# One recurrent-attention block with a feed-forward layer: a new order of the slots on all five engines

**Profile.** One profiled execution on the slowest core, in us unless ns is written; L12 is line 12 of the kernel. 1 busy time (PEld: TensorE's weight loads), 2 busy tenths in 40 slices (PEclk: granted clock), 3 DMA queues, 4 the chain that ended last, 5 costly groups with the idle time before them and its releaser, 6 DMA issues.

```text
span 663.9 us, 7839 instructions
## 1 busy us (share of the span) xinstructions
PE 510.3 (77%) x2256; PEld 330.5 (50%) x2256; DVE 548.3 (83%) x1024; ACT 337.1 (51%) x637; POOL 383.5 (58%) x181
## 2 busy tenths in 40 slices
PE   1674764569987979877987799697987796897891
PEld 0431332236654557545753576365754563475670
DVE  6899999998999799979999799979997999811101
ACT  4613222345447455475455645646556534667734
POOL 0357765776577467775586567746676656812101
PEclk9955877588989889888997989788988898798796
DMA  6554755554555364635554366436453564020000
GB/s 228 173 158 131 203 162 164 155 152 132 167 155 150 100 187 125 178 95 162 157 179 137 111 181 172 126 109 184 121 152 83 166 167 127 0 65 0 0 33 32
DMA packets 54730, 87.64 MB, mean 132 GB/s; under 512 B 5408, under 2 KB 19360, under 8 KB 54688
## 3 DMA queue, kind: packets, MB, share of 16 engines
q1 hardware_dynamic: 54112, 87.12, 45.4%
q10 hardware_dynamic: 576, 0.03, 0.1%
HBM read 78.74 MB, written 8.39 MB: 131 GB/s over the span
## 4 chain that ended last, share of the span: by engine, by line
PE 34%; issue 22%; DVE 20%; ACT 13%; POOL 10%; DMA 1%; POOLq 0%; ACTq 0%; DVEq 0%
DVE state L677 10%; PE p_c L375 10%; POOL prod L806 8%; PE p_c L348 7%; DVE p_u L667 4%; PE p_a L280 4%; PE p_y L323 4%; ACT sign L533 4%; PE p_c L336 3%; PE p_c L357 3%; ACT oo L460 2%; DVE stats L631 2%; ACT spk L460 2%; ACT hr L521 1%; PE p_c L366 1%
## 5 line engine op out<-in xcount | busy, mean ns | idle before, releaser
L806 POOL TENSOR_TENSOR prod<-state,qf 128x1024 f32<-128x1024 f32 x128 | 303.0, 2370 | 186.7 <-DVE state L677 171.0
L677 DVE TENSOR_TENSOR_SCAN state<-ret,p_u 128x512 f32<-128x512 f32 x256 | 307.9, 1208 | 0.0
L667 DVE TENSOR_TENSOR p_u<-vrep,p_k 128x512 f32<-128x512 f32 x256 | 171.8, 677 | 29.1 <-ACT p_k L465 29.1
L348 PE MATMUL p_c<-wproj_sb,ht 128*128 128x256 f32 x512 | 118.4, 383 | 1.3 <-ACT ht L523 1.3
L375 PE MATMUL p_c<-x1t,wfc_s 128*128 128x512 f32 x384 | 109.9, 439 | 3.6 <-POOL x1t L822 2.4
L280 PE MATMUL p_a<-xt,wqkv_s 128*128 128x512 f32 x276 | 91.7, 476 | 27.3 <-POOL xt L822 15.2
L348 PEld LDWEIGHTS p_c<-wproj_sb,ht 128*128 128x128 f32 x512 | 94.8, 190 | 29.1 <-issue 9.4
L375 PEld LDWEIGHTS p_c<-x1t,wfc_s 128*128 128x128 f32 x384 | 80.4, 214 | 34.6 <-issue 12.9
L280 PEld LDWEIGHTS p_a<-xt,wqkv_s 128*128 128x128 f32 x276 | 60.8, 230 | 66.1 <-POOL xt L822 20.7
L323 PE MATMUL p_y<-prod,summer 128*32 128x512 f32 x512 | 83.3, 729 | 7.0 <-POOL prod L806 7.0
L521 ACT ACTIVATE hr<-p_c 128x512 f32<-128x512 f32 x64 | 38.1, 595 | 54.1 <-PE p_c L375 52.0
(11 more groups left out here) (95 smaller groups left out, 501.0 us busy)
## 6 DMA issues: line engine op xcount, KB each, us to landing
vrep<-v_rows SPq DMA_DIRECT2D x256, 256.0 KB, 3.4
xa<-in_x SPq DMA_DIRECT2D x8, 512.0 KB, 5.2
v_rows<-vf SPq DMA_DIRECT2D x16, 256.0 KB, 3.4
x<-in_x SPq DMA_DIRECT2D x8, 512.0 KB, 4.1
out<-x SPq DMA_DIRECT2D x8, 512.0 KB, 3.1
prod<-in_w_fc SPq DMA_DIRECT2D x1, 1024.0 KB, 7.3
wproj_sb<-in_w_proj SPq DMA_DIRECT2D x1, 1024.0 KB, 9.7
state<-in_w_qkv SPq DMA_DIRECT2D x1, 512.0 KB, 5.2
```

The source lines that it names most:

```text
L348: last = pe.matmul(p_c[(u + 1) % 2][:, 0:D], ht[:, f, tokens(u)], wproj_sb[:, f, :], start=(f == 0), stop=(f == FT - 1))
L667: v.tensor_tensor(p_u[n % NU][:, :], vrep[:, n % NV, :], p_k[:, :], ALU.mult).then_inc(S["hebb_done"], 1)
L677: v.tensor_tensor_scan(state[:, s % NS, i, :], ret[:, r:r + 1].broadcast_to([P, L]), p_u[n % NU][:, :], 0.0, ALU.mult, ALU.add).then_inc(S ...
L806: p.tensor_tensor(prod[:, s % NZ, :, :], state[:, s % NS, :, :], qf[:, s // HS, :].unsqueeze(1).broadcast_to([P, 2, L]), ALU.mult).then_in ...
```

**Timings so far.**

| what | before |
|---|---|
| median of 3 runs | 665.38 us |
| the profiled execution: its time, its span | 665.73 us, 663.9 us |
| DVE busy | 548.3 us (83% of the span) |
| PE busy | 510.3 us (77%) |
| POOL busy | 383.5 us (58%) |
| ACT busy | 337.1 us (51%) |
| mean granted TensorE clock | 0.865 |

**Task.**

```python
def attn(x, W_qkv, W_o, W_LTM, ...):            # retention, coef: one 16x16 table per head
    q, k, v = (x @ W_qkv.T).reshape(B, L, 3, H, dk) ...
    k = (k - k.mean(-1)) / sqrt(k.var(-1) + 1e-5)
    def step(F, qkv_t):                          # one step per token
        q_t, k_t, v_t = qkv_t
        F = retention * F + coef * einsum('bhd,bhe->bhde', v_t, k_t)
        return F, einsum('bhde,bhe->bhd', W_LTM + F, q_t)
    _, y = scan(step, 0, (q, k, v))
    return y @ W_o.T

def ffn(x, W_fc, W_proj):
    y = square(relu(x @ W_fc.T)) @ W_proj.T      # 256 -> 1024 -> 256
    def step(mem, _):                            # 5 steps
        mem = 0.9 * mem + y - (mem > 1)
        return mem, (mem > 1)
    return spikes.sum(0) / 5

x = x + layernorm(attn(layernorm(x)))
x = x + layernorm(ffn(layernorm(x)))
```

**Modification.** No operation is added, dropped or resized. On every engine the operations get other slots. The up products of a batch all lie in slots 10 to 15 of iteration b + 1 (before: three there, at slots 14 and 15, and five in slots 0 to 3 of iteration b + 2). The spike counts of the batch ahead come in front of `turn_x1`, not behind it. `project_out` of both pairs is at slot 2 (before: slots 4 and 5), ahead of the preceding batch's `down`, now at slots 3 to 6 (before: 5 to 11). Norms 2 and 3 move ahead by two to four slots. Norm 4 moves from iteration b + 3 to slots 10 to 13 of b + 2, so that the eleventh iteration goes. On ACT the key copy is the first operation of slots 0 and 8, and the operations placed just before it are others.

```diff
@@ -178,7 +178,6 @@
             iteration(B - 1, True, True, True, False)
             iteration(B, False, True, True, False)
             iteration(B + 1, False, False, True, False)
-            iteration(B + 2, False, False, False, False)
 
         def tokens(u):
             return slice(u * P, (u + 1) * P)
@@ -250,8 +249,8 @@
                 for s in range(SLOTS):
                     spread_v(g, s)
                     if s == 4: store_v(g, 1)
-                    if s == 6 and g >= 3: store_out(g - 3)
-                    if s == 8 and g >= 1: load_again(g - 1)
+                    if s == 2 and g >= 3: store_out(g - 3)
+                    if s == 5 and g >= 1: load_again(g - 1)
                     if s == 13 and g < B - 1: store_v(g + 1, 0)
                     if s == 12 and g < B - 2: load_x(g + 2)
             store_out(B - 3)
@@ -337,22 +336,18 @@
                                          wo_sb[:, half, :], start=(half == 0), stop=(half == HALVES - 1))
                 last.then_inc(S["o_proj"], 1)
 
-            def down(b, u, part, next_too):
-                if part == 0:
-                    if u < 2:
-                        if u == 0: pe.wait_ge(S["h_done"], at(FT * (b + 1)))
-                        if next_too: pe.wait_ge(S["o_done"], at(2 * (b + 1) + u + 1))
-                    else:
-                        pe.wait_ge(S["yf_done"], at(TILES * b + u - 1))
-                for f in range(part * FT // 2, (part + 1) * FT // 2):
+            def down(b, u, next_too):
+                if u == 0: pe.wait_ge(S["h_done"], at(FT * (b + 1)))
+                if u < 2 and next_too: pe.wait_ge(S["o_done"], at(2 * (b + 1) + u + 1))
+                if u >= 2: pe.wait_ge(S["yf_done"], at(TILES * b + u - 1))
+                for f in range(FT):
                     last = pe.matmul(p_c[(u + 1) % 2][:, 0:D], ht[:, f, tokens(u)], wproj_sb[:, f, :],
                                      start=(f == 0), stop=(f == FT - 1))
-                if part == 1:
-                    last.then_inc(S["down_done"], 1)
-
-            def count_spikes(b, pair, next_too):
+                last.then_inc(S["down_done"], 1)
+
+            def count_spikes(b, pair):
                 pe.wait_ge(S["sign_done"], at(2 * b + pair + 1))
-                if next_too: pe.wait_ge(S["x1t_done"], at(KT * (b + 1) + pair + 1))
+                pe.wait_ge(S["yf_done"], at(TILES * b + 3 + pair))
                 for j in range(STEPS):
                     last = pe.matmul(p_c[(pair + 1) % 2][:, :], ident_b[:, :], sign[:, pair, j, :, :],
                                      start=(j == 0), stop=(j == STEPS - 1))
@@ -361,7 +356,7 @@
             def turn_x1(b, t):
                 pe.wait_ge(S["n3_done"], at(TILES * (b + 1)))
                 pe.wait_ge(S["o_done"], at(2 * (b + 1)))
-                pe.wait_ge(S["yf_done"], at(TILES * (b - 1) + 3 + t))
+                pe.wait_ge(S["spk_done"], at(2 * (b - 1) + t + 1))
                 for u in range(TILES):
                     last = pe.transpose(p_c[(t + 1) % 2][:, tokens(u)], oo[:, u, t * P:(t + 1) * P], ident_sb[:, :])
                 last.then_inc(S["x1_turned"], 1)
@@ -369,7 +364,6 @@
             def up(b, f):
                 pe.wait_ge(S["x1t_low"], at(KT * (b + 1)))
                 pe.wait_ge(S["relu_done"], at(FT * b + f - 1))
-                if f < 2: pe.wait_ge(S["spk_done"], at(2 * (b - 1) + f + 1))
                 for t in range(KT):
                     for i, j in PASSES:
                         last = pe.matmul(p_c[(f + 1) % 2][:, :], wfc_s[:, i, t, f * P:(f + 1) * P], x1t[:, j, t, :],
@@ -394,45 +388,40 @@
             def iteration(g, now, before, two_before, after):
                 b, b1, b2 = g + 1, g - 1, g - 2
                 for s in range(SLOTS):
-                    if g == 1 and s == 1:
-                        pe.wait_ge(S["weights_in"], 48)
-                        pe.wait_ge(S["wide_low"], 1)
-                    if before and s in (0, 2): sums(b1, 6 + s // 2)
+                    if g == 1 and s == 1: pe.wait_ge(S["weights_in"], 48)
+                    if g == 1 and s == 9: pe.wait_ge(S["wide_low"], 1)
+                    if before and s in (0, 1): sums(b1, 6 + s)
                     if now and s >= 4 and s % 2 == 0: sums(g, (s - 4) // 2)
-                    if two_before and s == 1: up(b2, 4)
                     if now:
                         if s == 0: project_v(g, 1)
                         if s == 1: project_k(g, 1)
                         if s == 2: key_variance(g, 1)
-                        if s == 3: project_q(g, 1)
-                    if two_before:
-                        if s == 0: up(b2, 3)
-                        if s == 1: up(b2, 5)
-                        if s in (2, 3): up(b2, 4 + s)
-                    if before and s in (4, 5): project_out(b1, s - 4)
+                    if before and s == 2:
+                        project_out(b1, 0)
+                        project_out(b1, 1)
+                    if now and s == 3: project_q(g, 1)
                     if now and s == 5: key_scale(g, 1)
-                    if two_before:
-                        if s in (5, 6): down(b2, 0, s - 5, before)
-                        if s in (6, 7): down(b2, 1, s - 6, before)
-                        if 8 <= s < 12: down(b2, s // 2 - 2, s % 2, before)
-                    if after and s == 12: project_q(b, 0)
-                    if before and s == 12:
+                    if two_before and 3 <= s < 7: down(b2, s - 3, before)
+                    if after:
+                        if s in (6, 7): turn_x(b, s - 6)
+                        if s == 10: project_v(b, 0)
+                        if s == 11: project_k(b, 0)
+                        if s == 12: key_variance(b, 0)
+                        if s == 13: project_q(b, 0)
+                        if s == 14: key_scale(b, 0)
+                    if two_before and s in (8, 9): count_spikes(b2, s - 8)
+                    if before and s == 9:
                         turn_x1(b1, 0)
                         turn_x1(b1, 1)
-                    if after and s == 13: key_scale(b, 0)
-                    if two_before and s == 13:
-                        count_spikes(b2, 0, before)
-                        count_spikes(b2, 1, before)
-                    if after:
-                        if s in (6, 7): turn_x(b, s - 6)
-                        if s == 9: project_v(b, 0)
-                        if s == 10: project_k(b, 0)
-                        if s == 11: key_variance(b, 0)
                     if before:
-                        if s == 14: up(b1, 0)
+                        if s == 10: up(b1, 0)
+                        if s in (11, 13):
+                            up(b1, s - 10)
+                            up(b1, s - 9)
+                        if s == 14: up(b1, 5)
                         if s == 15:
-                            up(b1, 1)
-                            up(b1, 2)
+                            up(b1, 6)
+                            up(b1, 7)
 
             run(iteration)
 
@@ -565,51 +554,74 @@
             copy_key(0, 0)
 
             def iteration(g, now, before, two_before, after):
-                b, b1, b2, b3 = g + 1, g - 1, g - 2, g - 3
+                b, b1, b2 = g + 1, g - 1, g - 2
                 for s in range(SLOTS):
-                    if before and now and s == 0: copy_key(g, 0)
-                    if b3 >= 0 and s == 0: deviation(4, b3)
-                    if b3 >= 0 and s == 1: norm(4, b3, spk, spk, "res_done", b3)
-                    if now and s == HS: copy_key(g, 1)
-                    if now and s == 0: copy_v(g, 1)
-                    if two_before and s == 0: hidden(b2, 3)
-                    if two_before and s == 1: hidden(b2, 4)
-                    if now and s == 1: square_k(g, 1)
-                    if two_before and s == 1: hidden(b2, 5)
-                    if now and s == 2: key_deviation(g, 1)
-                    if before and s == 3: copy_y(b1, 1)
-                    if now and s == 3: copy_q(g, 1)
-                    if now and s == 4: spread_k(g, 1)
-                    if two_before and s in (2, 3): hidden(b2, 4 + s)
-                    if after and s == 3: deviation(1, b)
-                    if before and s in (4, 5): copy_o(b1, s - 4)
-                    if after and s == 5: norm1(b)
-                    if before and s == 6: deviation(2, b1)
-                    if two_before and s == 6: copy_yf(b2, 0)
-                    if before and s == 8: norm(2, b1, oo, oo, "x1_done", b1)
-                    if two_before and s in (7, 9, 11): copy_yf(b2, (s - 5) // 2)
-                    if after and s == 9: copy_v(b, 0)
-                    if two_before and s == 9: signs(b2, 0)
-                    if two_before and s == 13: signs(b2, 1)
-                    if after and s in (6, 7): copy_xt(b, s - 6)
-                    if before and s == 10: deviation(3, b1)
-                    if now and s == 11: copy_y(g, 0)
```

(114 more changed lines are left out.)

**After the run.** The kernel now needs 3.6% less time.

The kernel after took 642.19 us (median of 4 runs, 640.93 to 645.3) against 666.05 us for the kernel before on the same chip (4 runs, 664.48 to 668.09). The ratio is 0.9636, with a 95% interval of 0.9601 to 0.967: 24 us, or 3.6%, faster. The profiled execution took 641.24 us, its span is 639.4 us.

The account below looks back on a forecast made before the run. The prediction took DVE to bound the kernel while scans run, and PE to be the path behind the last scan. Its sum was 665.4 - 25 - 5.5 + 2 = 637 us, 80% range 627 to 651 us.

Parts of the forecast that it names:

- The gain at the batch starts: Start of batches 2 to 7: key copy hides, saving 6 x 4.2 = 25 us of DVE's 29.1 us wait.
- one reason of the forecast: At batch starts, a DVE statistics pass (four about 1.4 us) between old key's last scan and new key's first product.
- New waits: Slots 10 to 15: crowded PE and ACT's in-order waits for norms likely make new DVE waits; 2 us taken off.
- DVE's own work stays the same: While scans run: DVE's own work was taken as unchanged by the change; no us added or saved.
- The tail: Behind the last scan: output projection at about 583 us, not 588.42, saves 5 to 6 us (5.5 in the sum).
- the rest of the tail keeps its length: Behind the last scan: apart from the earlier output projection, the tail was to stay as long as before.
- The danger that was named: Slots 10 to 15: PE falls behind, key copy late at seven batch starts, 5 us each, about 672 us; slower 0.05.

**Why the prediction held, and where its terms were off.**

**The cause.** The gain is DVE's wait for one operation: ACT's copy of the new key into the bank `p_k` no longer stands so long behind relu and square passes that wait for PE. Before, DVE waited 28.2 us in 12 waits for that copy while scans ran, up to 4.7 us at the start of a batch; after the change it is 0.5 us. With this copy alone moved ahead of the passes in the kernel before, and the other engines in their old order, the kernel took 637.7 us (ratio 0.9576, 0.9551 to 0.9601), against 642.2 us for the whole change and 666.0 us before. So the copy's place alone is enough for all of the 24 us, and the whole change is 4.5 us slower than that.

The change itself gets there in two ways at once: one pass stands ahead of the copy and not three, and the up products that the passes wait for run earlier on PE. With two passes put ahead of the copy again in the kernel after, three in all as before the change, DVE waited 11.1 us for the key and the kernel took 650.5 us (ratio 0.9774). So with three passes ahead the rest of the new order takes 17.1 us of the wait, and the copy's place 10.6 us more. That the 17.1 us are owed to PE's earlier up products is read from one batch start, where they begin 3.1 us before the last scan of the old key ends, and 0.8 us before the change; no run moved them alone. The two overlap: where the copy is moved alone, its place takes 25.8 us.

**The time.** 637 us was forecast, with a range of 627 to 651 us, and 642.2 us was measured: right in direction and in its main cause, 5 us too much gain.

**The gain at the batch starts, forecast at 25 us: about right.** The wait for the key fell by 27.7 us (28.2 to 0.5), and the six long waits at the batch starts, which the forecast meant, had been 25.5 us. It was read off the timeline of one batch start, where the 0.58 us copy stood behind three passes and DVE was idle for 4.65 us before it took up the new key. At this start in the kernel before:

```profile
430.53 0.67 DVE L659 TENSOR_TENSOR kf<-p_a,kc 128x512 f32<-128x512 f32 x1
...
432.83 0.67 DVE L667 TENSOR_TENSOR p_u<-vrep,p_k 128x512 f32<-128x512 f32 x1
...
435.65 1.38 DVE L631 BATCH_NORM_STATS2 stats<-spk 128x6 f32<-128x256 f32 x4
```

The new key was ready at 431.20 us and the last product with the old one was done at 433.50 us, but the copy ran only at 441.39 us. The last line answers one reason of the forecast, that the change puts a DVE statistics pass between the last scan of the old key and the first product with the new one. The kernel before had such a pass of 1.38 us in that place too, norm 4's, so at this start it was no part of the change, and DVE was idle for 4.65 us behind it. The Trainium skill, in "Trainium Architecture — The Big Picture", section "Inside one NeuronCore", says that each engine has its own instruction stream and meets the others only at semaphores. By that rule, the trace agrees: the key was ready at 431.20 us, and ACT, in its own order, got to it at 441.39 us.

**New waits, forecast at 2 us: too small.** DVE's other waits in the scans rose from 1.9 to 6.4 us. Of these, 4.1 us are for the deviation of the keys in slots 10 to 15, where PE now has all eight up products beside the next batch's projections. And the step "DVE's own work stays the same" holds for the whole kernel but not for the scans: norm 4 comes an iteration earlier, so one more of them falls under the scans, and DVE's busy time there rose from 484.5 to 486.1 us. The sum is -27.7 + 4.5 + 1.7 = -21.5 us, and the last scan ended 21.3 us earlier; the forecast had -25 + 2 = -23.

**The tail, forecast at 5.5 us: too large by 2.3 us.** Five up products no longer stand ahead of the last output projection, and it starts 5.2 us behind the last scan, not 12.0 us: 6.8 us, a little more than forecast. What failed is the step that "the rest of the tail keeps its length". Before, PE worked through the gap on those five products and the projection ran at a granted clock of 1.00; after, PE stands idle for 3.8 us while POOL makes the last products, the clock is 0.68 (a mix of the 1.2 and 2.4 GHz levels), and the 16 matmuls take 5.41 us and not 3.69. From the end of the projection to the first up product it is 26.5 us (25.6 before), and from there to the end 47.2 us (46.2 before). 6.8 - 1.7 - 0.9 - 1.0 = 3.2 us, the measured gain. What makes these last two stretches longer stays open. With 18 matmuls that nothing reads laid into that gap, the projection took 3.69 us at a clock of 1.00 again, and the kernel 640.2 us, too near to 642.2 us for the times alone to show it. The Trainium skill, in "TensorE: Matmul & The Clock Gate", section "What's actually happening", states that the throttled state is the default and that activity lifts it. By that rule, the trace agrees: 0.68 behind the gap, 1.00 with the gap filled.

**The danger that was named.** PE falling behind in the crowded slots, at 672 us, did not come true in this order: the waits for the key's deviation stayed at 0.3 to 0.4 us a batch but for one of 2.2 us. PE falls behind at another place when the up products go back to their old slots inside the new order of all the rest: no wait for the key was left, yet DVE waited 29.0 us in the scans for norm 2's input, for norm 3's deviation and for the key's scale, and the kernel took 668.1 us (ratio 1.0014, 0.9962 to 1.0065). So the new order needs its early up products, and all of the gain hangs on them there. In the old order it does not: with the copy moved alone they run late and the kernel took 637.7 us.

What stays open is which of the other moves costs the kernel after its 4.5 us against the copy moved alone. The rows give 3.7 us of DVE waits (6.9 against 3.2) and 1.7 us of DVE work in the scans, less 2.3 us of a shorter tail (84.3 against 86.6), together 3.1 us of the 3.4 us between the two spans; no single move was tried for it.

**What to carry to other kernels.**

When the bounding engine waits several us for an operation that takes 0.6 us, look at what stands ahead of that operation on its own engine and what those wait for. Move the short one first, alone: here that one move in ACT's order gave more (28 us) than the new order of all engines (24 us). In a new order the moves are not independent: the late up products go with 637.7 us in the old order of the rest (with the copy moved) and with 668.1 us in the new one, so try a move in the order in which it is to stand. In a tail, work on PE that looks like a hindrance may be holding its clock up: here 1.7 of the 6.8 us that its removal gave were lost again to a slower clock, so credit only part of the removal.

**What the runs showed of the hardware that was not expected.**

An idle PE of 3.8 us ahead of a burst of 16 matmuls made them 1.72 us longer (5.41 against 3.69 us) at a granted clock of 0.68 in place of 1.00, and 18 matmuls that nothing reads, of 4.7 us in all, laid into the gap took that back. In the scans the mean granted clock rose with the removal of DVE's waits, from 0.87 before to 0.90 after and 0.91 with the copy moved alone: PE gets the same work in less time and stands idle less.

Four runs of the kernel with late up products in the new order spread from 660.65 to 670.05 us, where the four with the copy moved alone spread over 1.4 us. The mean granted clock was 0.889 in the run of 660.65 us and 0.874 or 0.875 in the other three. A likely reason, not tried, is that there DVE waits on PE in every batch, so that what PE's clock does reaches the end; with the copy moved alone DVE waits 3.2 us in all the scans.
